# Key loop with a 257th probability column and a two-part context product, self stage and feed-forward fronts moved into the stages ahead

## The chip, the core and the metric

The kernel runs on one core of one Trainium2 chip. The metric is device microseconds for one execution of the whole program; the engines are TensorE (PE; its weight loads are PEld), VectorE (DVE), ScalarE (ACT), GpSimd (POOL) and SyncE (SP), whose queue issues all DMAs.

## What is computed

One block of a transformer on 64 contexts of 32 tokens (2048 tokens, 512 features): cross attention to a context of 257 rows, self attention over each 32 tokens, and a feed-forward net with rounded weights and activations, each on a layer norm of the running sum. Cut to what matters here:

```python
kv_c = kv @ W_kvc                                   # 257 x 512 by 512 x 128, per context
scores = (q_nope . k_nope + q_rope . k_rope) * scale   # 16 heads, a window of 9 keys per token
attn = softmax(where(good, scores, NEG))            # over 257 keys
x = x + (attn . v) @ W_o                            # cross attention
x = x + self_attention(layernorm(x))                # 16 heads of 32, causal
x = x + bitlinear(silu(gate) * up, w_down)          # gate, up = bitlinear(layernorm(x), w)
# bitlinear: activations to 8 bits by the row's maximum, weights to -1, 0, 1 by their mean
```

## The kernel before, in words

The program is four blocks one after another; at the end of a block all engines meet. Within a block each engine has its own list of instructions, written out by hand, and semaphores order them. First and last rounds are unrolled, the middle is a hardware loop.

**Query stage** (to 200 us). Layer norm of 16 tiles of 128 tokens, then products of the weights, made while the raw weights lie in the buffer `qn_st`. ScalarE copies each fp32 weight to fp32r (`L368` to `L370`), VectorE subtracts the copy from the original (`L305` to `L307`), so that a product of two fp32 values is made of three fp32r products (`SPLIT`). `wkvc` (512 x 128) is loaded as it is, in fp32.

**Key stage** (209 to 896 us), a loop over 64 contexts, called slots here. In slot n TensorE makes, in this order, the rotary keys (`L889`, three matmuls of 258 columns), the turned keys (`L897`), half the scores (`L902`), turns the probabilities of n-2 (`L926`), part of an out product (`L948`), the other scores (`L913`, `L914`, `L902`), the latent keys of slot n+1 (`latent_keys`, `L879`: four fp32 matmuls of 257 columns, straight from the loaded context `cx`, which the trace shows as eight records) and the values of n-2 (`L939`). VectorE adds the mask to the scores with their maximum (`L717`), joins it with the 257th key's mask and scales (`L721`, `nb`); ScalarE takes the exponentials with their sums (`L798`) and that of the 257th key alone (`L800`, `e_last`); VectorE adds the two (`L706`, `tot`) and inverts; GpSimd scales the probabilities (`L641`), makes the masks (`L629`, `L630`) and the low parts of the queries (`L635`, `L637`). SP loads the next context when `kv_done` has counted the product that read its buffer (`L591`). At the end SP stores the last tile of `x_mid` and waits for all stores.

**Self stage** (896 to 1182 us), a loop over 16 tiles. Ahead of it SP loads two tiles of x, the four weights `Sq`, `Sk`, `Sv`, `So` and the other 14 tiles (`L1091` to `L1096`). ScalarE and VectorE split each weight in a high and a low part (`L1339`, `L1271`, `L1343`, `L1274`). Only after the fourth low part does SP load the first raw feed-forward weights, which VectorE turns to -1, 0, 1 (`negatives` `L1222`, `ternary` `L1228`), and VectorE starts tile 0 (`L1277`). Per tile TensorE makes q, k, v (`L1367`), turns them (`L1428`, `L1432`), turns the next tile (`L1375`), makes scores (`L1398`), values (`L1386`) and the out product (`L1410`). The scores and the values share four banks of PSUM, so `value_product` waits for the scores' copies (`L1381`). ScalarE copies scores and values in four pieces each (`L1301`, `L1313`).

**Feed-forward stage** (1182 to 1397 us), a loop over 16 tiles. Its front is a chain of small steps for tile 0, then for tile 1: statistics (`L1558`), norm (`L1568`), maximum (`L1571`), scales, rounding on ScalarE (`L1642`) and GpSimd (`L1539`), turning (`L1687`), copy (`L1647`); only then does the first gate product (`L1714`) run. The chain reads

```python
                pe.wait_ge(set_s, 4)
                turn_x(0)
                pair(0)
```

## Time and profile before

| | us |
|---|---|
| median of 3 runs | 1398.46 (1396.93 to 1399.88) |
| the profiled execution, its own time | 1399.23 |
| its span, first to last instruction | 1397.4 |
| mean granted clock of TensorE, share of full | 0.973 |
| TensorE busy | 1301.5 (93%) |
| VectorE busy | 982.7 (70%) |
| ScalarE busy | 776.3 (56%) |
| GpSimd busy | 624.9 (45%) |

The time outside the span is 1.8 us. A matmul's record is longer than the distance to the next one, since matmuls are pipelined: costs are read from the starts of records. A bracket at a row's end gives the engine's idle time just ahead of it and what ended it; "x6" means that six instructions are merged in the row.

### The profile page before, as it was taken

The numbers are of one execution on the slowest core, as the hardware profiler recorded it, in microseconds if no ns is written. First come the engines' busy times: TensorE is split into PE (matmuls) and PEld (weight loads), VectorE is DVE, ScalarE is ACT, GpSimd is POOL, SyncE is SP. The second block draws the span as 40 slices with busy tenths as digits, with TensorE's granted clock in tenths as the row PEclk, the third lists the DMA queues.
The fourth block names the chain that finished last, engine by engine and source line by source line (L and its number), as shares of the span: only waits on it lengthen the run. The fifth ranks groups of instructions, "written<-read, shape, count | busy, mean of one in ns | idle before, by whom it ended". The sixth has DMA issues, their size and how long they took to land. (4 is left out here: it accounts for less than half of the span.)

```text
span 1397.4 us, 25412 instructions
## 1 busy us (share of the span) xinstructions
PE 1301.5 (93%) x8130; PEld 1044.1 (75%) x8130; DVE 982.7 (70%) x2665; ACT 776.3 (56%) x1682; POOL 624.9 (45%) x527
## 2 busy tenths in 40 slices
PE   7899978899999999999999999669999995899997
PEld 6688866788898888888888888457787873444443
DVE  6643325877777777777777776279999993788884
ACT  3434435666666666666666665125455553566664
POOL 1123325655655556556455564024554552344332
PEclk9999998999999999999999999879999997999999
DMA  7524545444443444444444441341111100000000
GB/s 239 202 106 189 233 196 166 135 139 123 135 145 119 141 134 128 141 126 139 134 128 144 124 131 58 137 188 61 54 45 49 63 23 1 9 23 23 15 23 31
DMA packets 95623, 153.63 MB, mean 110 GB/s; under 512 B 9168, under 2 KB 67408, under 8 KB 93520
## 3 DMA queue, kind: packets, MB, share of 16 engines
q1 hardware_dynamic: 95568, 152.92, 32.8%
q8 instruction: 32, 0.52, 0.2%
q14 instruction: 23, 0.19, 0.0%
HBM read 119.33 MB, written 33.55 MB: 109 GB/s over the span
## 5 line engine op out<-in xcount | busy, mean ns | idle before, releaser
L641 POOL TENSOR_TENSOR pr<-pr,rinv 128x1024 f32<-128x1024 f32 x64 | 121.2, 1894 | 273.7 <-ACT dist L806 265.7
L948 PE MATMUL ps<-wvo,yt 128*128 128x512 f32 x768 | 208.6, 409 | 1.6 <-DVE yt L701 1.6
L798 ACT ACTIVATE pr<-pr,nb 128x256 f32<-128x256 f32 x256 | 127.2, 498 | 122.5 <-DVE nb L721 122.5
L948 PEld LDWEIGHTS ps<-wvo,yt 128*128 128x128 f32 x768 | 144.4, 188 | 33.5 <-DVE yt L701 2.0
L1367 PE MATMUL s_ps<-self_wqkv,s_xnt 128*128 128x512 f32 x576 | 145.3, 406 | 2.7 <-ACT s_xnt L1294 1.4
L879 PE MATMUL ps<-cx,wkvc 128*128 128x257 f32 x512 | 124.1, 384 | 8.7 <-PEq L170 8.7
L1367 PEld LDWEIGHTS s_ps<-self_wqkv,s_xnt 128*128 128x128 f32 x576 | 108.1, 192 | 30.6 <-ACT self_wqkv L1339 1.7
L902 PE MATMUL ps<-kvt,qn 128*128 128x256 f32 x768 | 128.8, 290 | 0.0
L692 DVE TENSOR_TENSOR pt<-ps,pt 128x512 fp32r<-128x512 f32 x128 | 88.3, 691 | 53.0 <-ACT pt L825 51.0
L939 PE MATMUL ps<-pt,kvr 128*128 128x512 f32 x384 | 111.8, 426 | 0.3 <-ACT pt L825 0.2
L879 PEld LDWEIGHTS ps<-cx,wkvc 128*128 128x128 f32 x512 | 93.9, 192 | 20.3 <-issue 8.9
L902 PEld LDWEIGHTS ps<-kvt,qn 128*128 128x128 f32 x768 | 105.4, 191 | 0.0
L717 DVE CUSTOM_DVE_ANT_0 pr<-ps,mask 128x256 f32<-128x256 f32 x256 | 97.0, 420 | 11.3 <-issue 8.1
L635 POOL TENSOR_TENSOR qn<-qn_l,qn 128x512 fp32r<-128x512 f32 x64 | 83.0, 1296 | 17.8 <-ACT qn L791 12.8
L248 POOL TENSOR_TENSOR ln_buf<-ln_buf 128x512 f32<-128x512 f32 x32 | 41.3, 1292 | 106.0 <-DVE ln_buf L334 106.0
L706 DVE TENSOR_TENSOR tot<-rsum,e_last 128x4 f32<-128x4 f32 x64 | 62.6, 979 | 35.1 <-ACT e_last L800 35.1
L825 ACT CAST pt<-ps 128x512 fp32r<-128x512 f32 x128 | 75.2, 589 | 17.0 <-PE ps L926 17.0
L939 PEld LDWEIGHTS ps<-pt,kvr 128*128 128x128 f32 x384 | 71.8, 188 | 16.4 <-DVE pt L692 0.9
L637 POOL TENSOR_TENSOR qrt<-qr_l,qrt 64x512 fp32r<-64x512 f32 x64 | 82.3, 1287 | 0.4 <-ACT qrt L793 0.4
L811 ACT CAST kvr<-ps 128x512 fp32r<-128x512 f32 x64 | 37.4, 585 | 72.6 <-PE ps L897 72.6
L394 ACT COPY qn_st<-ps_q 128x512 f32<-128x512 f32 x64 | 37.6, 588 | 71.4 <-PE ps_q L487 71.4
L331 DVE TENSOR_TENSOR ln_buf<-ps_q,tq 128x512 f32<-128x512 f32 x32 | 22.1, 692 | 77.9 <-PE ps_q L476 53.2
(206 smaller groups left out, 3220.4 us busy)
## 6 DMA issues: line engine op xcount, KB each, us to landing
cx<-in_ctxT SPq DMA_DIRECT2D x64, 514.0 KB, 3.4
qn_d<-qn_st SPq DMA_DIRECT2D x8, 2048.0 KB, 6.3
qn_l<-qn_d SPq DMA_DIRECT2D x128, 128.0 KB, 2.6
qr_l<-qr_d SPq DMA_DIRECT2D x128, 128.0 KB, 2.8
wch<-in_Wffn SPq DMA_DIRECT2D x64, 192.0 KB, 2.8
wraw<-in_Wffn SPq DMA_DIRECT2D x16, 768.0 KB, 4.7
qr_d<-ln_buf SPq DMA_DIRECT2D x16, 512.0 KB, 4.8
ln_buf<-in_x SPq DMA_DIRECT2D x16, 256.0 KB, 4.6
```

Source lines behind the costliest of these rows:

```text
L635: pool.tensor_tensor(qn[:, u, 1, :], qn_l[:, u, :], qn[:, u, 0, :].bitcast(F32), ALU.subtract).then_inc(qnl_s, 1)
L637: pool.tensor_tensor(qrt[0:R, u, :], qr_l[0:R, u, :], qrt[0:R, u, :].bitcast(F32), ALU.subtract).then_inc(qrl_s, 1)
L641: pool.tensor_tensor(pr[:, u], pr[:, u], rinv[:, u, :].rearrange("p (a b) -> p a b", b=1).to_broadcast([P, 4, LM]), ALU.mult).then_inc(pr_ ...
L692: last = dve.tensor_tensor(pt[:, 1, k, :], (PT0, PT1)[k], pt[:, 0, k, :].bitcast(F32), ALU.subtract)
L717: last = dve.tensor_tensor_reduce(pr[:, u, g, :], S[:, g, :], mask[:, u, 0:LM], 1.0, 2 * NEG, ALU.add, ALU.max, mx[:, g:g + 1])
L798: act.activation(pr[:, u, g, :], pr[:, u, g, :], ACT.Exp, bias=nb[:, u, g:g + 1], scale=XSCALE, accum_out=rsum[:, u, g:g + 1])
L825: act.copy(pt[:, 0, k, :], (PT0, PT1)[k]).then_inc((t0_cp, t1_cp)[k], 1)
L879: last = pe.matmul(KV[:, 0:LK], wkvc[:, c, :], cx[:, u, c * LK:(c + 1) * LK], start=(c == 0), stop=(c == DC - 1))
L902: pe.matmul(S[:, g, :], qn[:, u, a, g * P:(g + 1) * P], kvt[:, b, 0:LM], start=(i == 0), stop=False)
L939: last = pe.matmul(OB, kvr[:, r, a, k, :], pt[:, b, k, :], start=(i == 0), stop=(i == 5))
L948: last = pe.matmul(CB, yt[:, ty, b, k, :], wvo[:, a, head(k), :], start=(k + i == 0), stop=(k == H - 1 and i == 2))
L1367: last = pe.matmul(bank, xnt[:, a, c, :], wqkv[:, b, i, c, :], start=(k + c == 0), stop=(k + c == 2 + DC - 1))
```

## The change

In the **key stage** the mask of the 257th key is written as a 257th column beside the scores, the mask and maximum step starts from it and gives the bias at once, and the exponentials run over 257 columns; `e_last`, `smask`, `mx` and `tot` are gone. Each loaded context is split: ScalarE copies it to fp32r, GpSimd subtracts (1028 columns each), and `latent_keys` is twelve fp32r matmuls of 258 columns. `wkvc` is split in the query stage. SP loads a context when `context_low` has read its buffer.

A staging buffer `e.stage` lies through all stages. At the key stage's end SP loads the self weights into it, and VectorE and GpSimd do the norm of the first tile; the wait for the stores of `x_mid` moves into the self stage. There VectorE no longer waits for the fourth weight, which it splits inside tile 0, and SP loads raw feed-forward weights after the third.

In the last tiles of the **self stage** the front of feed-forward tiles 0 and 1 is done beside the attention; the values of tile 14 go to other banks; the copies of the last scores and values are shared by ScalarE and VectorE.

Core of the diff:

```diff
+                dve.tensor_tensor(wkvc[:, 1].rearrange("p c n -> p (c n)"), wkvc_st,
+                                  wkvc[:, 0].rearrange("p c n -> p (c n)").bitcast(F32), ALU.subtract)
...
+                act.copy(wkvc[:, 0].rearrange("p c n -> p (c n)"), wkvc_st)
...
-                            sp.wait_ge(kv_done, n - 1)
+                            sp.wait_ge(cxl_s, n - 1)
                             sp.dma_start(cx[:, u, :], ctxT[bass.ds(n, 1), :, :].rearrange("a p n -> (a p) n")).then_inc(cx_in[u], 16)
                             sp.wait_ge(qnl_s, n - 1)
                         for g in range(2):
@@ -619,16 +738,32 @@
                     load(p)
                 store_mid(TILES - 3, 1)
                 load_residual(TILES - 1, 1)
+                sp.dma_start(e.raw(0), Sq.rearrange("p c n -> p (c n)")).then_inc(e.w_in[0], 16)
+                sp.wait_ge(xm_out, 16)
+                sp.dma_start(e.xn0[:], x_mid[:, 0, :]).then_inc(e.w_in[0], 16)
+                sp.wait_ge(qnl_s, B)
+                sp.wait_ge(qrl_s, B)
+                sp.dma_start(e.raw(1), Sk.rearrange("p c n -> p (c n)")).then_inc(e.w_in[1], 16)
+                sp.wait_ge(wpart_s, B)
+                sp.wait_ge(nb_s, B)
+                sp.dma_start(e.raw(2), Sv.rearrange("p c n -> p (c n)")).then_inc(e.w_in[2], 16)
                 store_mid(TILES - 2, 0)
+                sp.wait_ge(t1_done, B)
+                sp.dma_start(e.raw(3), So.rearrange("p c n -> p (c n)")).then_inc(e.w_in[3], 16)
                 store_mid(TILES - 1, 1)
-                sp.wait_ge(xm_out, 16 * TILES)
...
+                def context_low(m, u):
+                    pool.wait_ge(cxh_s, m + 1)
+                    pool.tensor_tensor(cxs[:, u, 1, :, 0:LK], cx[:, u, :].rearrange("p (c n) -> p c n", c=DC),
+                                       cxs[:, u, 0, :, 0:LK].bitcast(F32), ALU.subtract).then_inc(cxl_s, 1)
...
                 def window(s):
-                    pool.tensor_scalar(mask[:, s % 2, :], dist[:, s % 2, :], LOOKBACK ** 2 / 4 + 0.5, NEG, ALU.is_gt, ALU.mult)
-                    pool.tensor_scalar(smask[:, s:s + 1], dist[:, s % 2, LM:LK], LOOKBACK ** 2 / 4 + 0.5, XSCALE * NEG,
-                                       ALU.is_gt, ALU.mult).then_inc(mask_s, 1)
+                    u = s % 2
+                    pool.tensor_scalar(mask[:, u, :], dist[:, u, 0:LM], LOOKBACK ** 2 / 4 + 0.5, NEG, ALU.is_gt, ALU.mult)
+                    pool.tensor_scalar(pr[:, u, :, LM:LK], dist[:, u, LM:LK].rearrange("p (a b) -> p a b", a=1).to_broadcast([P, 4, 1]),
+                                       LOOKBACK ** 2 / 4 + 0.5, -XSCALE * NEG, ALU.is_gt, ALU.mult).then_inc(mask_s, 1)
...
-
+                        if not (lastp and s >= 6):
+                            context_low(n + 2, s % 2)
+
+                pool.memset(e.power[:], -0.5).then_inc(e.set_s, 1)
+                for u in range(2):
+                    pool.tensor_copy(cxs[:, u, :, :, LK:LK + 1], ident[:, 0:2 * DC].rearrange("p (a c n) -> p a c n", a=2, n=1))
+                context_low(0, 0)
                 queries_low(0, 0)
                 pool.wait_ge(dist_s, 1)
                 window(0)
+                context_low(1, 1)
                 pair(0)
...
+                def inverse(m, u):
                     dve.wait_ge(exp_s, m + 1)
-                    dve.tensor_tensor(tot[:], rsum[:, u, :], e_last[:, u, :], ALU.add).then_inc(rinv_s, 1)
-                    dve.wait_ge(rinv_s, 2 * m + 1)
-                    dve.reciprocal(rinv[:, u, :], tot[:]).then_inc(rinv_s, 1)
+                    dve.reciprocal(rinv[:, u, :], rsum[:, u, :]).then_inc(rinv_s, 1)
 
...
-                        last = dve.tensor_tensor_reduce(pr[:, u, g, :], S[:, g, :], mask[:, u, 0:LM], 1.0, 2 * NEG,
-                                                        ALU.add, ALU.max, mx[:, g:g + 1])
-                    last.then_inc(s_read, 1)
-                    dve.wait_ge(s_read, n + 1)
-                    dve.tensor_scalar(nb[:, u, :], mx[:], mask[:, u, LM:LK], -XSCALE, ALU.max, ALU.mult).then_inc(nb_s, 1)
+                        last = dve.tensor_tensor_reduce(pr[:, u, g, 0:LM], S[:, g, :], mask[:, u, :], -XSCALE, pr[:, u, g, LM:LK],
+                                                        ALU.add, ALU.min, nb[:, u, g:g + 1])
+                    last.then_inc(nb_s, 1)
...
                 dve.tensor_reduce(wsum[:, 0:3], wpart[:], AX.X, ALU.add)
+                dve.wait_ge(e.w_in[0], 32)
+                self_norm_stats(dve, e, e.xn0[:], 0)
+                self_norm(dve, e, e.xn0[:], e.xn0[:], 0)
                 residual(TILES - 1, 1, 8 * TILES)
...
+                def context_high(m, loads, u):
+                    act.wait_ge(cx_in[u], loads)
+                    after(act, kv_done, m - 1)
+                    act.copy(cxs[:, u, 0, :, 0:LK], cx[:, u, :].rearrange("p (c n) -> p c n", c=DC)).then_inc(cxh_s, 1)
+
...
 
-                def exps(m, u, s):
+                def exps(m, u):
                     act.wait_ge(nb_s, m + 1)
                     for g in range(4):
-                        act.activation(pr[:, u, g, :], pr[:, u, g, :], ACT.Exp, bias=nb[:, u, g:g + 1],
-                                       scale=XSCALE, accum_out=rsum[:, u, g:g + 1])
-                    act.activation(e_last[:, u, :], nb[:, u, 0:4], ACT.Exp, bias=smask[:, s:s + 1]).then_inc(exp_s, 1)
+                        last = act.activation(pr[:, u, g, :], pr[:, u, g, :], ACT.Exp, bias=nb[:, u, g:g + 1],
+                                              scale=-1.0, accum_out=rsum[:, u, g:g + 1])
+                    last.then_inc(exp_s, 1)
 
...
                     after(pe, kvt_s, m)
-                    for c in range(DC):
-                        last = pe.matmul(KV[:, 0:LK], wkvc[:, c, :], cx[:, u, c * LK:(c + 1) * LK],
-                                         start=(c == 0), stop=(c == DC - 1))
+                    for i, (a, b) in enumerate(SPLIT):
+                        for c in range(DC):
+                            last = pe.matmul(KV[:, 0:LK + 1], wkvc[:, a, c, :], cxs[:, u, b, c, :],
+                                             start=(i + c == 0), stop=(i == 2 and c == DC - 1))
                     last.then_inc(kv_done, 1)
...
                 sp.dma_start(x_all[:, 0:2, :], x_mid[:, 0:2, :]).then_inc(x_in, 16)
-                for i, src in enumerate((Sq, Sk, Sv)):
-                    sp.dma_start(raw[:, i, :], src.rearrange("p c n -> p (c n)")).then_inc(w_in[i], 16)
-                sp.dma_start(ts[:], tab_s).then_inc(t_in, 16)
-                sp.dma_start(wo_raw, So.rearrange("p c n -> p (c n)")).then_inc(o_in, 16)
+                sp.dma_start(ts[:], tab_s).then_inc(x_in, 16)
+                sp.wait_ge(xm_out, 16 * TILES)
                 sp.dma_start(x_all[:, 2:TILES, :], x_mid[:, 2:TILES, :]).then_inc(x_rest_in, 16)
...
-                sp.wait_ge(wl_s, 4)
+                sp.wait_ge(wl_s, 3)
...
+                pool.wait_ge(wl_s, 4)
+                pool.tensor_copy(f.identb, ident[:]).then_inc(f.set_s, 1)
+                front_quantise(pool, f, 0)
+                pool.wait_ge(last_cp, 1)
                 mask_scores(TILES - 1)
+                front_rsqrt(pool, f, 1)
+                values_low(TILES - 2)
                 scale_probs(TILES - 1)
-                values_low(TILES - 2)
                 values_low(TILES - 1)
+                front_quantise(pool, f, 1)
...
                         if more:
                             norm_stats(n + 1)
-                        after(dve, wt_s, n)
-                        negatives(n, u, 16 * p + 16)
+                        else:
+                            front_stats(dve, f, x_all[:, 0, :], 0)
+                        if not start:
+                            after(dve, wt_s, n)
+                            negatives(n, u, 16 * p + 16)
                         if more:
                             norm(n + 1, 1 - u)
+                        else:
+                            dve.wait_ge(wl_s, 4)
...
+                        if start:
+                            weights_low(3, wo)
+                            negatives(n, u, 16)
                         ternary(n, u)
...
+                        if not more:
+                            front_scale(dve, f, wsc, 0, 0)
...
-                                      wqkv[:, 0, i, :, :].rearrange("p c n -> p (c n)").bitcast(F32), ALU.subtract).then_inc(wl_s, 1)
-                dve.wait_ge(wh_s, 4)
-                dve.tensor_tensor(wo[:, 1].rearrange("p c n -> p (c n)"), wo_raw,
-                                  wo[:, 0].rearrange("p c n -> p (c n)").bitcast(F32), ALU.subtract).then_inc(wl_s, 1)
-                dve.wait_ge(t_in, 16)
-                dve.wait_ge(wl_s, 4)
...
+                dve.wait_ge(sc_done, TILES)
+                for b in (2, 3):
+                    last = dve.tensor_copy(*scores_block(b))
+                last.then_inc(last_cp, 1)
+                front_stats(dve, f, x_all[:, 1, :], 1)
                 softmax_front(TILES - 1)
                 softmax_back(TILES - 1)
                 turn_probs(TILES - 1)
                 residual(TILES - 2)
+                dve.wait_ge(av_done, TILES)
+                dve.wait_ge(ol_s, TILES - 1)
+                for h in (2, 3):
+                    last = dve.tensor_copy(*values_block(h))
+                last.then_inc(last_cp, 1)
+                front_norm(dve, f, x_all[:, 1, :], 1)
+                front_scale(dve, f, wsc, 1, 1)
                 residual(TILES - 1)
 
...
-                    for b in range(TB):
-                        r = slice(32 * b, 32 * b + 32)
-                        last = act.copy(pr[r, :, :].rearrange("p (g h) k -> p g h k", g=G), SB[r, :, :, b, :])
+                    for b in range(2 if isinstance(n, int) and n == TILES - 1 else TB):
+                        last = act.copy(*scores_block(b))
                     last.then_inc(sc_cp, 1)
...
+                        else:
+                            act.wait_ge(f.set_s, 3)
+                            front_round(act, f, 0)
...
                 scores(TILES - 1)
+                values(TILES - 2, True)
                 exps(TILES - 1)
-                values(TILES - 2)
+                act.activation(warm[:], f.magic[:], ACT.Silu)
+                front_copy(act, f, FXT, 0)
                 values(TILES - 1)
+                front_round(act, f, 1)
 
...
-                value_product(TILES - 2, 0)
-                out_product(TILES - 2, (v_cp, TILES))
+                pe.wait_ge(res_s, TILES - 2)
+                value_product(TILES - 2, 0, OTHER_BANKS)
+                pe.wait_ge(of_s, TILES - 1)
+                pe.wait_ge(f.set_s, 4)
+                front_turn(pe, f, FXT, 0)
+                out_product(TILES - 2, (of_s, TILES - 1))
+                pe.wait_ge(sc_cp, TILES)
+                pe.wait_ge(last_cp, 1)
                 value_product(TILES - 1, 1)
                 out_product(TILES - 1, (res_s, TILES - 1))
 
...
-                act.wait_ge(set_s, 4)
-                act.activation(sg[:, 0, 0:1], magic[:], ACT.Silu)
-                round_x(0)
-                copy_x(0)
-                round_x(1)
...
-                pe.wait_ge(set_s, 4)
-                turn_x(0)
```

`front_stats`, `front_norm`, `front_scale`, `front_round`, `front_quantise`, `front_turn` and `front_copy` are the steps of the feed-forward front as they were (`L1557` to `L1581`, `L1639` to `L1647`, `L1683`), now functions that both stages call; `self_norm_stats`, `self_norm` and `self_rsqrt` are those of `L1165` to `L1179` and `L1113`.

## Rows read from the trace of the kernel before

**Rows 1.** the page's slices: TensorE's granted clock in tenths, 40 slices of 34.9 us.

```profile
PEclk9999998999999999999999999879999997999999
```

**Rows 2.** a window of the key loop: busy us (instructions) of PE, PEld, DVE, ACT, POOL.

```profile
500.00:600.00 100.00, 100.00 (x612) 89.67 (x611) 75.10 (x249) 65.11 (x175) 55.91 (x49) 1.00 0.42 130
```

**Rows 3.** timeline of TensorE over one slot: start us, us, instruction.

```profile
607.62 1.90 PE L879 MATMUL ps<-cx,wkvc 128*128 128x257 f32 x8
609.17 1.75 PE L939 MATMUL ps<-pt,kvr 128*128 128x512 f32 x6
...
612.15 0.53 PE L889 MATMUL ps<-kvt,wkr 128*128 128x258 f32 x3
612.51 0.45 PE L897 MATMUL ps<-identr,kvt 128*128 128x128 f32 x4
...
617.96 1.90 PE L879 MATMUL ps<-cx,wkvc 128*128 128x257 f32 x8
```

**Rows 4.** timeline of ScalarE, then GpSimd, in the same slot.

```profile
606.44 0.63 ACT L793 CAST qrt<-qr_l 128x512 fp32r<-128x512 f32 x1
608.90 0.51 ACT L798 ACTIVATE pr<-pr,nb 128x256 f32<-128x256 f32 x1 [1.83 <-DVE nb L721]
...
606.21 1.89 POOL L641 TENSOR_TENSOR pr<-pr,rinv 128x1024 f32<-128x1024 f32 x1 [4.33 <-ACT dist L806]
...
610.93 1.30 POOL L637 TENSOR_TENSOR qrt<-qr_l,qrt 64x512 fp32r<-64x512 f32 x1
```

**Rows 5.** all instructions of line 706: ns least/median/most.

```profile
L706 DVE TENSOR_TENSOR tot<-rsum,e_last x64: 161/1035/1123, 224.4 to 869.5; 128x4 f32<-128x4 f32 x64
```

**Rows 6.** timeline of VectorE, then TensorE, in the query stage.

```profile
69.22 3.20 DVE L319 TENSOR_TENSOR wn<-ps_q,wn 128x512 fp32r<-128x512 f32 x5
...
69.96 5.37 PE L453 MATMUL ps_q<-qn_st 128*64 128x128 f32 x32 [3.28 <-DVE wn L319]
```

**Rows 7.** timeline of TensorE, the key stage's first product.

```profile
208.78 3.77 PE L879 MATMUL ps<-cx,wkvc 128*128 128x257 f32 x8 [8.68 <-PEq L170]
```

**Rows 8.** what the fold matmul of line 910 waited for: us, times.

```profile
  ACT kps L815: 5.5, 10
```

**Rows 9.** timeline from key to self stage: VectorE, ScalarE, GpSimd.

```profile
893.26 0.69 DVE L726 TENSOR_TENSOR xres<-ps,xres 128x512 f32<-128x512 f32 x1 [11.14 <-PE ps L948]
...
896.38 0.10 POOL L1110 MEMSET s_power<- 128x1 f32 x1 [24.50 <-POOLq L582]
...
903.02 1.90 ACT L1339 CAST self_wqkv<-wt 128x2048 fp32r<-128x2048 f32 x1 [22.10 <-DMA wt<-in_Sq]
...
906.12 6.69 DVE L1271 TENSOR_TENSOR self_wqkv<-wt,self_wqkv 128x2048 fp32r<-128x2048 f32 x3
913.59 2.29 DVE L1274 TENSOR_TENSOR self_wo<-wraw,self_wo 128x2048 fp32r<-128x2048 f32 x1 [0.78 <-ACT self_wo L1343]
...
922.84 1.28 DVE L1222 TENSOR_SCALAR wneg<-wraw,half 128x512 bf16<-128x512 f32 x3 [5.75 <-DMA wraw<-in_Wffn]
...
931.55 0.69 DVE L1183 TENSOR_TENSOR s_xnt<-s_ps,s_xnt 128x512 fp32r<-128x512 f32 x1 [1.46 <-ACT s_xnt L1294]
```

**Rows 10.** timeline from self to feed-forward stage: VectorE, ScalarE, TensorE.

```profile
1146.49 0.69 DVE L1193 TENSOR_TENSOR s_rc<-s_ps,ts 128x512 f32<-128x512 f32 x1 [2.22 <-PE s_ps L1367]
...
1182.73 0.69 DVE L1558 BATCH_NORM_STATS2 f_stats<-x_all 128x6 f32<-128x512 f32 x1 [0.32 <-PEq L1088]
...
1164.29 2.34 ACT L1313 COPY s_of<-s_ps 32x512 f32<-32x512 f32 x4
...
1161.07 1.17 PE L1386 MATMUL s_ps<-s_pt,s_v 32*128 32x128 f32 x32 [2.66 <-ACT s_pr L1301]
1167.33 5.49 PE L1410 MATMUL s_ps<-self_wo,s_ot 128*128 128x512 f32 x12 [5.09 <-ACT s_ot L1317]
...
1177.33 4.36 PE L1410 MATMUL s_ps<-self_wo,s_ot 128*128 128x512 f32 x12 [3.12 <-ACT s_ot L1317]
...
1190.02 1.89 PE L1714 MATMUL f_g<-wt,f_xqt 128*128 128x512 bf16 x4 [0.68 <-ACT f_xqt L1647]
```

410 lines of the change are left out of this document (214 added, 196 removed).

## The prediction

> **What bounds the kernel now.** I read the granted clock over the span first, then busy time by stretch, then one stretch of each stage in order of time. The clock is full but for three dips, at the end of the query stage, around 900 us and around 1180 us [rows 1]: these are the joints between the stages, where TensorE has idled. In the key loop TensorE is busy for 100 of 100 us, VectorE for 75, ScalarE for 65 and GpSimd for 56 [rows 2]. One slot is the distance between two latent key products, 617.96 - 607.62 = 10.34 us [rows 3]. Here only what TensorE itself does counts, as long as the others keep up. At the joints it is the reverse: chains of waits on loads, ScalarE and VectorE bound the time.
>
> **Latent keys, in each slot.** The fp32 product holds the array from 607.62 to 609.17, 1.55 us for four matmuls. The three fp32r matmuls of 258 columns of line 889 take 612.51 - 612.15 = 0.36 us, 0.120 each [rows 3]. Twelve make 1.44 us: 0.11 less per slot. The product of the first slot stands at the start, so 63 slots count: **-7.0 us**. Bounds: one column per cycle at the full 2.4 GHz would be 258 / 2.4 = 0.1075 us, 1.29 for twelve, -16.4 us. On the other side each matmul has a weight load of its own, and loads keep their port busy for 89.67 us in 611 [rows 2], 0.147 each; twelve at that rate are 1.76 us, +13 us. I take the 0.120, since those matmuls have the same form, width and load for each.
> The Trainium skill (TensorE: Matmul & The Clock Gate, Back-to-back issue gap) gives an isolated matmul at full clock N / 2.4 + 2.5 ns, 110 ns here. By it the loop would give -14.5 us and the sum would be near 1358; the row of line 889 says 0.120, and by that I go.
>
> **What feeds it.** ScalarE's copy of 1028 columns lies between its 2048 in 1.90 us [rows 9] and its 512 in 2.34 / 4 = 0.585 [rows 10]: 1.03 us. It stands behind the rotary query copy, which ends at 607.07, and ahead of the exponentials at 608.90, before which ScalarE idles 1.83 us [rows 4]. VectorE's separate bias step (about 0.25 us) is gone, so they could start at 608.65; the copy ends near 608.1. Cover left: 0.5 us. The exponential `e_last` goes too. GpSimd's subtraction of 1028 columns is priced by its 1024 in 1.89 us: 1.95 us. It follows the low queries that end at 612.23 and is done at 614.2; TensorE wants it at 617.96, 3.8 us later. GpSimd idles 4.33 us per slot [rows 4], of which 2.4 stay. SP's load of a context now waits for that subtraction. It is behind the same queue as before (queries, rotary queries, feed-forward chunk), and the copy that reads it comes a slot later: nothing. The joined 257th column costs ScalarE one element in 257. The addition of line 706 goes: it takes 161 ns at best and 1035 ns in the middle [rows 5], and whoever waits behind it on VectorE gains. In the full slots that is nobody on TensorE's path: nothing. In ten early slots the fold matmul waited for that chain, 5.5 us in all [rows 8]. Between 0 and -5.5 I take **-2.5 us**, since another wait (the rotary low part) follows closely.
>
> **Query stage.** ScalarE copies 512 more columns (0.58) and VectorE subtracts them (3.20 / 5 = 0.64) ahead of the splits on which line 453 waits 3.28 us [rows 6]. Partly they overlap: **+1.1 us** (0 to 1.25). The `wkvc` load only changes its target.
>
> **Start of the key stage.** The first product starts at once, at 208.78 [rows 7]. Now ScalarE's copy (1.03), three small GpSimd instructions (0.1) and the subtraction (1.95) come first: +3.1 us. At the low clock twelve narrow fp32r matmuls may win back up to 0.9 of the 3.77 us. The chain key, rotary, scores hangs on it: **+2.6 us** (2.2 to 3.1).
>
> **Key stage's end.** SP issues five more DMAs (four weights, one tile) ahead of the last two stores, each behind a wait that should end before the last out product begins, at 893.26 - 11.14 = 882 us [rows 9]; the last store waits for VectorE at 893.95 anyway. VectorE's norm of tile 0 with GpSimd's power, about 2.4 us, lies in the 11.14 us in which VectorE waits for the last out product [rows 9]. Nothing; without that cover it would cost 2.4.
>
> **Start of the self stage.** Before: VectorE ends at 893.95 and the next block begins at 896.38, as SP waits for the stores. Line 1339 waits for its weight until 903.02. The three low parts run from 906.12 and the fourth to 915.88. Then 5.75 us pass until raw weights land. From 922.84 to 930.09 VectorE does negatives, norm, both ropes and ternary, 7.25 us. It waits 1.46, and the low part of tile 1 ends at 932.24 [rows 9]. After: a joint without a DMA takes 0.32 us [rows 10] and SP's issue as much, so ScalarE copies the first weight at 894.5, to 896.4. Tokens copy 0.6, VectorE's low part 0.7: 897.7. Three low parts 6.7: 904.4. Mean, four small steps: 905.0. Statistics of tile 1 take 1.2 (915.88 to 922.84 - 5.75 [rows 9]), the power 0.6: 906.8. The 7.25: 914.05. Fourth low part 2.3: 916.3. Low part of tile 1: 917.0. That is 932.2 - 917.0 = **-15.2 us** (-12.5 if a load is late, -17 if TensorE's clock rises early). The load of 14 tiles starts at about 896.5, once the stores have landed, and the raw weights at 904.4, 8 us ahead of their reader. Next bound: VectorE itself.
>
> **End of the self stage.** Before the last tile's rope VectorE idles 2.22 us [rows 10]. Statistics and norm of feed-forward tile 0, 1.1 + 1.25 us, fill it: 0.1 late, and it is caught, since TensorE has work queued until 1158.4. The values of tile 14 waited 2.66 us for the scores' copies, to 1161.07, and now start at 1158.4. ScalarE rounds tile 0 (0.8), makes two copies (1.2) to 1159.9, then eight smaller ones, of which four cost 2.34 as now and four about 0.25 each, to 1163.1, and the cast (0.6). The out product starts at 1163.7 instead of 1167.33. From there to the next one at 1177.33 it was 10.0; two of four copies go to VectorE, -1.2. The last starts at 1172.5 and ends near 1176.9, not 1181.7: **-4.8 us**. These products run at the low clock (5.49 and 4.36 us for twelve [rows 10]); an earlier rise would give up to 4 us more, a longer queue on ScalarE (Silu table, 1.3 us, beside free time) up to 3 less.
>
> **Feed-forward front.** From 1182.73 to 1190.02, 7.3 us [rows 10], the chain goes: **-7.2 us**. Rounding of tile 1 is done 1 us before the end.
>
> **Sum.** +1.1 + 2.6 - 2.5 - 7.0 - 15.2 - 4.8 - 7.2 = -33.0 us against the profiled execution's 1399.2 (a span of 1397.4 and 1.8 around it): 1366.2. The median of the runs lies 0.8 below that execution, so **1365.5 us**.
>
> **Rivals.** *The key loop gives nothing back or loses.* Twelve weight loads at 0.147 bound the product. For: the load port is 90% busy [rows 2]. Against: line 889 has a load for each matmul at 0.120. In the middle of the bounds, +0.1 per slot, 1365.5 + 7 + 6.5 = 1379. Chance 0.15.
> *More is won.* The product runs at a column per cycle (-9.4 more), or the clock stays up at the joints (-3 to -4). For: both are bounded only by rows at other places. Time 1356, chance 0.18. The rule of the Trainium skill above (same page and section) falls here, with its 1358.
> *Slower: GpSimd becomes the bound of the key loop.* Its work per slot is 10.34 - 4.33 = 6.0 us, 7.95 with the subtraction. If the strided subtraction took over 4.3 us instead of 1.95, every slot would be as long as GpSimd's list. Outside the loop about 26 us are gained, so it decides from +0.41 per slot, a subtraction of 4.8 us. At 5.3 us it is +0.95 per slot, +60: 1399.2 - 26 + 60 = 1433. Against: 1024 columns in 1.89. Chance 0.02.
> *The early loads are not early*, because something in SP's queue holds them past the block's end: then only the joint (2 us) is won of the 15.2, 1379. Against: every wait in front of them is for work of the key loop or of tile 14, ahead of 882 us. Chance 0.04.
> The forecast itself: 0.61.
>
> **Numbers.** The range 1353.5 to 1379 takes in the forecast with its bounds, the second rival, the fourth and half of the first, 0.86 of the chance. About 0.2% (2.8 us) is what a measurement of this kernel can tell from no change. Faster by more: all but the slow rival and a remainder where several terms miss, 0.97; within: 0.01; slower: 0.02.
>
> **What would show it.** Line 889's twin, the latent key product, should hold the array 1.44 us, the slot be 10.23 us and TensorE busy for 100 of 100 us; a wait there for GpSimd's low context would speak for the slow rival. The exponentials should start within 0.3 us of where they do in the slot. The self stage's tile 1 should get its low part 23 us after the last residual of the key stage, not 38.3. The first gate product should start about 1 us after the last self residual. The forecast is wrong if the slot is longer than 10.34 us, or if any joint shows a wait on a DMA longer than 2 us.

## The result, and the profile after

The changed kernel takes 1351.46 us (median of 4 runs, 1349.16 to 1351.97), the kernel before 1398.17 beside it. The ratio is 0.9661, 95% interval 0.9648 to 0.9673: 47 us faster. The prediction was 1365.5 with a range down to 1353.5. The direction was right; the gain was 14 us larger than forecast and lies below the range. The profiled execution took 1351.11 (span 1349.3, mean granted clock 0.983). TensorE is busy for 95% of the span (93% before), ScalarE 61%, GpSimd 57%, VectorE 68%.

The two traces are laid side by side at points that both have. Each difference is after less before; the fourth column is what the stretch since the last point won or lost, the fifth what the forecast had for it.

| point | before | after | difference | stretch | forecast |
|---|---|---|---|---|---|
| first latent product | 208.78 | 213.66 | +4.88 | +4.9 | +4.2 |
| second | 219.90 | 225.34 | +5.44 | +0.6 | -0.5 |
| tenth | 297.69 | 296.44 | -1.25 | -6.7 | -3.4 |
| last key residual ends | 893.95 | 877.93 | -16.02 | -14.8 | -5.9 |
| low part of tile 1 ends | 932.24 | 900.88 | -31.36 | -15.3 | -15.2 |
| last tile of the self stage starts | 1143.40 | 1110.85 | -32.55 | -1.2 | 0 |
| first gate product | 1190.02 | 1142.28 | -47.74 | -15.2 | -12.0 |
| end of the span | 1397.4 | 1349.3 | -48.1 | -0.4 | 0 |

So 12.2 us of the gain beyond the forecast lie in the key loop (second product to last residual) and 3.2 at the end of the self stage.

One slot of the changed kernel, timeline of TensorE (start us, us, instruction; answers to [rows 3]):

```profile
608.49 1.61 PE L1031 MATMUL ps<-cxs,wkvc 128*128 128x258 f32 x12
609.94 1.55 PE L1091 MATMUL ps<-pt,kvr 128*128 128x512 f32 x6
611.32 1.56 PE L1100 MATMUL ps<-wvo,yt 128*128 128x512 f32 x6
...
615.06 0.60 PE L1062 MATMUL ps<-kps,fold 128*128 128x256 f32 x2
615.30 1.76 PE L1100 MATMUL ps<-wvo,yt 128*128 128x512 f32 x6
616.90 0.28 PE L1065 MATMUL ps<-krot,qrt 128*128 128x256 f32 x1
...
618.56 0.65 PE L1031 MATMUL ps<-cxs,wkvc 128*128 128x258 f32 x4
```

The slot is 618.56 - 608.49 = 10.07 us, not 10.23. From its first record to the first of the next group the product takes 1.45 us, as forecast. But the six values matmuls behind it (`L1091`, `L939` before) take 611.32 - 609.94 = 1.38 us by the same measure (1.39 in the middle of the slots), where they took 1.59 in [rows 3]. Every other group is within 0.02 us of before. Note the other out product: 1.40 us behind the values, 1.60 behind the fp32 fold. The records of the values alone, least/median/most ns, first in the slot of before, then in that of after:

```profile
L939 PE MATMUL ps<-pt,kvr x6: 392/396/582, 609.2 to 610.5; 128*128 128x512 f32 x6
```

```profile
L1091 PE MATMUL ps<-pt,kvr x6: 389/392/401, 609.9 to 611.1; 128*128 128x512 f32 x6
```

One matmul of six, the first, is 190 ns longer before. The starts of the records tell where this time belongs. The eight records of the fp32 product start 0.22 us apart, (609.15 - 607.62) / 7, but the first record of the values starts 0.02 to 0.03 us after the eighth. The end of that stretch by itself, in the kernel before:

```profile
609.15 0.38 PE L879 MATMUL ps<-cx,wkvc 128*128 128x257 f32 x1
609.17 0.81 PE L939 MATMUL ps<-pt,kvr 128*128 128x512 f32 x2
```

So the 0.19 us by which the product's last record is cut short stand in the record behind it. At the product's own pace its eight records are 8 x 0.218 = 1.74 us, not 1.55; the twelve fp32r records, 0.12 apart to the last, are 1.45. The trace of before held a comparison for this: in its last slot, where no latent keys follow, the values stand behind an fp32r matmul and take 1.40 us.

```profile
865.80 0.28 PE L914 MATMUL ps<-krot_lo,qrt 128*128 128x256 f32 x1
865.91 1.56 PE L939 MATMUL ps<-pt,kvr 128*128 128x512 f32 x6
867.31 1.04 PE L926 MATMUL ps<-ident,pr 128*128 128x128 f32 x8
```

The start of the key stage, GpSimd and then TensorE. The wait is on the low context, whose subtraction takes 2.18 us (1.95 in the forecast; 2.19 on average in the loop):

```profile
211.43 2.18 POOL L759 TENSOR_TENSOR cxs<-cx,cxs 128x1028 fp32r<-128x1028 f32 x1 [0.77 <-ACT cxs L933]
```

```profile
213.66 2.95 PE L1031 MATMUL ps<-cxs,wkvc 128*128 128x258 f32 x12 [12.01 <-POOL cxs L759]
...
225.34 1.74 PE L1031 MATMUL ps<-cxs,wkvc 128*128 128x258 f32 x12
```

VectorE from the key to the self stage (answers to [rows 9]). From the end of the last residual, 877.93, to the end of tile 1's low part, 900.88, it is 22.95 us: the 23 of the forecast, 38.3 before. The 5.75 us wait for raw weights is gone. The negatives take 2.24 us here, 1.28 in the next tile.

```profile
877.24 0.69 DVE L866 TENSOR_TENSOR xres<-ps,xres 128x512 f32<-128x512 f32 x1 [8.84 <-PE ps L1100]
...
881.75 6.68 DVE L1420 TENSOR_TENSOR self_wqkv<-stage,self_wqkv 128x2048 fp32r<-128x2048 f32 x3
...
895.93 2.24 DVE L1371 TENSOR_SCALAR wneg<-stage,half 128x512 bf16<-128x512 f32 x3
...
900.20 0.68 DVE L1332 TENSOR_TENSOR s_xnt<-s_ps,s_xnt 128x512 fp32r<-128x512 f32 x1
```

The end of the self stage, TensorE (answers to [rows 10]). The last out product takes 3.06 us, not 4.36, and the first gate 1.02, not 1.89: the clock is up.

```profile
1130.39 4.50 PE L1590 MATMUL s_ps<-self_wo,s_ot 128*128 128x512 f32 x12 [0.25 <-ACT s_ot L1490]
...
1138.17 3.06 PE L1590 MATMUL s_ps<-self_wo,s_ot 128*128 128x512 f32 x12 [2.17 <-ACT s_ot L1490]
1142.28 1.02 PE L1817 MATMUL f_g<-wt,stage 128*128 128x512 bf16 x4 [1.05 <-PEq L1243]
```

### The profile page after: what moved, and what is told of

It reads as the page before. It is cut to its first block and busy times, and to the rows that moved or that the text cites. A ratio compares the mean times of both kernels' runs of the same rounds, so it can differ in the third digit from the quotient of the medians.

```text
span 1349.3 us, 25885 instructions
## 1 busy us (share of the span) xinstructions
PE 1276.3 (95%) x8386; PEld 1037.5 (77%) x8386; DVE 919.0 (68%) x2541; ACT 825.4 (61%) x1683; POOL 763.7 (57%) x593
## 5 line engine op out<-in xcount | busy, mean ns | idle before, releaser
L776 POOL TENSOR_TENSOR stage<-stage,rinv 128x1024 f32<-128x1024 f32 x64 | 121.4, 1896 | 121.6 <-ACT stage L953 114.2
L945 ACT ACTIVATE stage<-stage,nb 128x257 f32<-128x257 f32 x256 | 127.8, 502 | 54.9 <-DVE nb L859 54.9
L759 POOL TENSOR_TENSOR cxs<-cx,cxs 128x1028 fp32r<-128x1028 f32 x64 | 140.4, 2193 | 0.8 <-ACT cxs L933 0.8
L1031 PE MATMUL ps<-cxs,wkvc 128*128 128x258 f32 x768 | 104.3, 286 | 12.0 <-POOL cxs L759 12.0
L859 DVE CUSTOM_DVE_ANT_0 stage<-ps,stage 128x256 f32<-128x256 f32 x256 | 109.6, 480 | 8.7 <-issue 8.6
L1031 PEld LDWEIGHTS ps<-cxs,wkvc 128*128 128x128 f32 x768 | 98.4, 192 | 12.2 <-POOL cxs L759 12.2
L1091 PE MATMUL ps<-pt,kvr 128*128 128x512 f32 x384 | 99.9, 395 | 0.3 <-ACT pt L972 0.2
L770 POOL TENSOR_TENSOR qn<-stage,qn 128x512 fp32r<-128x512 f32 x64 | 83.0, 1296 | 5.2 <-ACT qn L938 0.2
L827 DVE SCALAR_TENSOR_TENSOR kp<-ps,tk 128x256 f32<-128x256 f32 x64 | 31.2, 488 | 77.8 <-PE ps L1041 77.8
L772 POOL TENSOR_TENSOR qrt<-stage,qrt 64x512 fp32r<-64x512 f32 x64 | 82.1, 1282 | 0.3 <-ACT qrt L940 0.3
L515 ACT COPY stage<-ps_q 128x512 f32<-128x512 f32 x64 | 37.6, 588 | 71.4 <-PE ps_q L608 71.4
L1091 PEld LDWEIGHTS ps<-pt,kvr 128*128 128x128 f32 x384 | 67.4, 188 | 12.6 <-DVE pt L836 0.8
```

Source lines behind the costliest of these rows:

```text
L759: pool.tensor_tensor(cxs[:, u, 1, :, 0:LK], cx[:, u, :].rearrange("p (c n) -> p c n", c=DC), cxs[:, u, 0, :, 0:LK].bitcast(F32), ALU.subtr ...
L770: pool.tensor_tensor(qn[:, u, 1, :], qn_l[:, u, :], qn[:, u, 0, :].bitcast(F32), ALU.subtract).then_inc(qnl_s, 1)
L772: pool.tensor_tensor(qrt[0:R, u, :], qr_l[0:R, u, :], qrt[0:R, u, :].bitcast(F32), ALU.subtract).then_inc(qrl_s, 1)
L776: pool.tensor_tensor(pr[:, u, :, 0:LM], pr[:, u, :, 0:LM], rinv[:, u, :].rearrange("p (a b) -> p a b", b=1).to_broadcast([P, 4, LM]), ALU. ...
L859: last = dve.tensor_tensor_reduce(pr[:, u, g, 0:LM], S[:, g, :], mask[:, u, :], -XSCALE, pr[:, u, g, LM:LK], ALU.add, ALU.min, nb[:, u, g: ...
L945: last = act.activation(pr[:, u, g, :], pr[:, u, g, :], ACT.Exp, bias=nb[:, u, g:g + 1], scale=-1.0, accum_out=rsum[:, u, g:g + 1])
```

## Experiments

Diffs are against the changed kernel unless said otherwise. Times are medians of 4 or 5 runs. The question of the first four: where do the 0.2 us come from that the values took less, and what is each half of the key loop's change worth?

**The split undone, all else kept.**

```diff
-                    for i, (a, b) in enumerate(SPLIT):
-                        for c in range(DC):
-                            last = pe.matmul(KV[:, 0:LK + 1], wkvc[:, a, c, :], cxs[:, u, b, c, :],
...
+                    for c in range(DC):
+                        last = pe.matmul(KV[:, 0:LK], wkvc[:, 0, c, :], cx[:, u, c * LK:(c + 1) * LK],
```

(and the copies and subtractions for it out)

> The changed kernel with the context split alone undone: the latent product is four fp32 matmuls straight from the loaded context again, all the rest of the change stays. Theory W (a weight load does not run beside an fp32 product, so the first matmul behind one pays for its load, 0.19 us, and the split saved that as well as 0.11 in the product itself): slot 10.34 us again, product 1.55, the first matmul of the values (L1091 in the changed kernel) has a record of about 580 ns instead of 389, and the six take 1.59 instead of 1.38. With 62 slots at +0.27, the query stage 1.5 shorter and the start of the key stage 2.5 shorter: 1351 + 17 - 4 = 1364. Rival R (the values became faster through something else in the change, such as the 257th column or fewer copies on ScalarE, and the split saved only the 0.11 that was forecast): slot 10.18, values 1.38, 1351 + 7 - 4 = 1354.

1367.81 us, ratio to before 0.9778 (0.9745 to 0.9810). One slot of its timeline:

```profile
604.94 1.90 PE L1004 MATMUL ps<-cx,wkvc 128*128 128x257 f32 x8
606.49 1.76 PE L1064 MATMUL ps<-pt,kvr 128*128 128x512 f32 x6
608.09 1.55 PE L1073 MATMUL ps<-wvo,yt 128*128 128x512 f32 x6
```

The product takes 1.55, the values 1.60, the slot 10.35. The extra 0.2 us came back with the fp32 product alone, so rival R falls. The kernel also divides the early slots: from the third to the eighth product they last 9.35 us before, 8.85 here, 8.56 in the changed kernel. The 257th column's side gives 0.5 per slot there, the split 0.3.

**A 2-column matmul ahead of the values**, once in fp32, once in fp32r, to see whether the type of the matmul before makes the first one slow.

```diff
                             after(pe, yl_s, m)
+                            pe.matmul(OB[:, 0:2], fold[:], ident[:, 0:2], start=True, stop=True)
```

> The changed kernel with one fp32 matmul of 2 columns (constant operands) put ahead of the first matmul of the values in each slot, into a region that the values overwrite. Theory W: the values' first matmul pays for its load again, its record near 580 ns, and the slot grows by 0.19 plus the small matmul itself, estimated at 0.1 from two halves of a 128-column fp32 transpose at 0.11: 10.07 + 0.3 = 10.37, total about 1351 + 18 = 1369. Rival R (no such exposed load; what made the values slow in the kernel before was the size of the fp32 product or its operands from the context buffer): the slot grows by the small matmul alone, 0.1 or less, total 1357 at most, record of the first values matmul 390 ns.

> The control to the run before: the same 2-column matmul at the same place, but in fp32r. Theory W: no exposed load behind it; the slot grows by 0.07 at most (a 128-column fp32r transpose takes 0.073 with its load), total 1351 + 4 = 1355, record of the first values matmul 390 ns. Rival R expects the same as for the fp32 one within 0.05 per slot.

1365.73 and 1356.09 us. Timelines, fp32 first:

```profile
605.48 0.28 PE L1087 MATMUL ps<-ident,fold 128*128 128x2 f32 x2
605.62 1.64 PE L1092 MATMUL ps<-pt,kvr 128*128 128x512 f32 x6
```

```profile
602.44 0.17 PE L1087 MATMUL ps<-identr 128*128 128x2 f32 x1
602.47 1.65 PE L1092 MATMUL ps<-pt,kvr 128*128 128x512 f32 x6
```

Neither expectation was met. The slots grow by 0.23 and 0.09 us, but in both kernels the first values matmul has a record of 475 to 483 ns: 0.08 more than behind a wide fp32r matmul, whichever type stands before it. That two columns are too few to cover a weight load would fit this, but no run takes it apart. What the pair does show is that time can stand in the record of the matmul behind the one that causes it. A wide matmul came next.

**A 256-column fp32 matmul ahead of the values.**

```diff
+                            pe.matmul(OB[:, 0:LM], fold[:], tk[:, 0:LM], start=True, stop=True)
```

> The 2-column matmuls did not tell fp32 from fp32r: behind either the first matmul of the values had a record of 480 to 500 ns, 0.1 more than 390, since two columns cover no load. Here the matmul put ahead of the values is fp32 and 256 columns wide, like the fold. Theory W (the load that follows does not run beside an fp32 matmul, however wide): the record of the first matmul of the values is 580 ns, and the slot grows by 0.24 for the matmul itself (the fold takes that) and 0.19 for the load: 10.07 + 0.43 = 10.50, total 1351 + 27 = 1378. Rival (what matters is only how long the matmul before runs, and 256 columns in fp32 are long enough): record 390 ns, slot 10.31, total 1366.

1378.27 us, ratio 0.9850 (0.9830 to 0.9871):

```profile
605.58 0.59 PE L1087 MATMUL ps<-tk,fold 128*128 128x256 f32 x2
605.83 1.75 PE L1092 MATMUL ps<-pt,kvr 128*128 128x512 f32 x6
607.41 1.56 PE L1101 MATMUL ps<-wvo,yt 128*128 128x512 f32 x6
```

0.25 for the matmul, 1.58 for the values, the longest record 585 ns, and the total 27 us up. These are the numbers of theory W, but the run doesn't prove its mechanism. The reading by the starts of the records gives the same sum: two records at 0.215 are 0.43 us, of which the matmul's own row shows 0.25.

The kernel before tells the two apart, at a place where narrower fp32 matmuls stand ahead of fp32r ones: the 128-column transposes of the self stage. TensorE, and then the records of the out product behind them:

```profile
1017.55 0.60 PE L1432 MATMUL s_ps<-ident,s_qk 128*128 128x128 f32 x4
1017.99 0.60 PE L1375 MATMUL s_ps<-ident,s_xn 128*128 128x128 f32 x4
1018.35 1.89 PE L1410 MATMUL s_ps<-self_wo,s_ot 128*128 128x512 f32 x7
```

```profile
L1410 PE MATMUL s_ps<-self_wo,s_ot x12: 393/398/489, 1018.3 to 1021.0; 128*128 128x512 f32 x12
```

The transposes start (1017.99 - 1017.55) / 4 = 0.11 us apart, and the out product starts 0.03 us after the last of them: 0.08 us of that last one are missing. The record behind is 0.09 us longer (489 ns, 398 in the middle). Theory W has 0.19 there, "however wide"; the length of the fp32 record ahead gives 0.08. So W falls in its mechanism: the fp32 matmul costs its full records, and the last one is cut short in the trace.
The Trainium skill (TensorE: Matmul & The Clock Gate, Step-by-step: what each phase is for) says that TensorE pulls the next weight load ahead of the matmul in flight. The trace agrees, behind fp32 matmuls too: in the kernel before, the load for the first values matmul starts at 609.15 with the last fp32 record and is over at 609.34, before that record's 0.22 us are.

```profile
609.15 0.19 PEld L939 LDWEIGHTS ps<-pt,kvr 128*128 128x128 f32 x1
```

**The 257th column undone, the split kept.** Separate bias step, `e_last` and the addition `tot` are back.

```diff
-                    dve.reciprocal(rinv[:, u, :], rsum[:, u, :]).then_inc(rinv_s, 1)
+                    dve.tensor_tensor(tot[:], rsum[:, u, :], e_last[:, u, :], ALU.add).then_inc(rinv_s, 1)
+                    dve.wait_ge(rinv_s, 2 * m + 1)
+                    dve.reciprocal(rinv[:, u, :], tot[:]).then_inc(rinv_s, 1)
```

> The changed kernel with the 257th probability column alone undone (separate bias step, separate exponential and addition, masks as before). Forecast's theory: nothing in the full slots, since TensorE is busy for 100 of 100 us, and the early slots lose what the shorter chain gave there, 2.5 us by the forecast, up to 5 by the trace: slot 10.07, total 1353.5 to 1356. Rival: ScalarE has only 0.74 us of idle time ahead of the exponentials in a slot of the changed kernel, and the extra exponential (about 0.25) and the later start (0.25 for the bias step) eat it up, so that the slot becomes longer than 10.07: at +0.1 per slot 1360.

1456.44 us, ratio 1.0417 (1.0399 to 1.0434): 105 us slower than the changed kernel and 58 slower than before. Neither theory had that. VectorE, GpSimd and TensorE in one slot:

```profile
609.25 3.25 DVE L853 TENSOR_TENSOR tot<-rsum,e_last 128x4 f32<-128x4 f32 x1 [0.79 <-ACT e_last L955]
612.54 0.18 DVE L855 RECIPROCAL rinv<-tot 128x4 f32<-128x4 f32 x1
```

```profile
609.04 1.29 POOL L775 TENSOR_TENSOR qrt<-stage,qrt 64x512 fp32r<-64x512 f32 x1
610.30 2.18 POOL L763 TENSOR_TENSOR cxs<-cx,cxs 128x1028 fp32r<-128x1028 f32 x1
```

```profile
613.75 0.48 PE L1070 MATMUL ps<-kps,fold 128*128 128x256 f32 x1 [1.37 <-ACT kps L970]
```

The addition of 4 elements starts while GpSimd subtracts the rotary queries and ends at 612.50, 0.02 us after GpSimd's next instruction, the context's subtraction, has ended at 612.48. The key chain on VectorE stands behind it, and TensorE waits 1.37 us at the fold. In the kernel before the same line took 161 ns at best and 1035 in the middle [rows 5]. There it stands beside the rotary query subtraction alone, which ends at 610.93 + 1.30 = 612.23 [rows 4]; the addition ends 0.02 us later:

```profile
611.20 1.05 DVE L706 TENSOR_TENSOR tot<-rsum,e_last 128x4 f32<-128x4 f32 x1 [0.49 <-ACT e_last L800]
```

**The same, with an addition that reads one tile.** Against the kernel just told:

```diff
-                    dve.tensor_tensor(tot[:], rsum[:, u, :], e_last[:, u, :], ALU.add).then_inc(rinv_s, 1)
+                    dve.tensor_reduce(tot[:], sums[:, u], AX.X, ALU.add).then_inc(rinv_s, 1)
```

> The run without the 257th column, 1456 us, showed its addition of two 4-element tiles on VectorE lasting 3.2 us, to the end of GpSimd's subtraction for the context. This kernel is that one with the addition written as a reduction over one tile that holds both terms. Theory P (a VectorE instruction that reads two tiles of SBUF waits while GpSimd goes from one instruction to the next; one with a single SBUF input does not): the reduction takes 0.2 us, the slot falls from 11.6 us to 10.1, the total from 1456 to 1353 to 1361. Rival (any VectorE instruction at that place waits for GpSimd, or the whole chain of the separate exponential is what costs): the reduction takes over 1 us too and the total stays above 1400.

1355.45 us, ratio 0.9693 (0.9674 to 0.9713). Line 853, all 64:

```profile
L853 DVE TENSOR_REDUCE tot<-sums x64: 160/161/165, 231.2 to 855.6; 128x4 f32<-128x8 f32 x64
```

One instruction, with the same operands in another layout, is worth 101 us. The slot is 10.05 us and the third to seventh 8.57, both as in the changed kernel. The kernel is still 4.0 us slower than the changed one: 2.0 of them lie in the second slot (10.14 against 8.18 us), the rest was not traced. So nearly all of the 257th column's worth was to take this addition out of the way: without that, the context split would have made the kernel slower than before.
The Trainium skill (SBUF — State Buffer, Who interferes with whom) says it: a VectorE instruction with two SBUF inputs contends with a GpSimd instruction that reads SBUF, a `tensor_reduce` never. The trace agrees, 3180 ns in the middle against 161.

**GpSimd's subtraction made twice**, for the slow rival of the prediction.

```diff
+                        pool.tensor_tensor(e.stage[:, 0:DC * LK].rearrange("p (c n) -> p c n", c=DC),
+                                           cx[:, u, :].rearrange("p (c n) -> p c n", c=DC),
+                                           cxs[:, u, 0, :, 0:LK].bitcast(F32), ALU.subtract)
```

> The changed kernel with GpSimd's subtraction for the context made twice in each slot but the last eight (the first result goes to a scratch area). Theory (GpSimd has 1.94 us of idle time per slot left, and the second subtraction takes 2.19): GpSimd's list becomes 10.32 us long and bounds the slot, total 1351 + 0.25 x 55 = 1365; the slot of the slow rival would begin here. Rival (GpSimd idles for another reason, and what follows its subtraction is needed sooner than a whole slot later): TensorE waits for the low context or the probabilities already at less, slot 10.5 or more, total 1375 or more.

1370.36 us, ratio 0.9795 (0.9767 to 0.9823). GpSimd no longer idles:

```profile
608.91 2.21 POOL L761 TENSOR_TENSOR stage<-cx,cxs 128x1028 f32<-128x1028 f32 x1
611.08 2.21 POOL L764 TENSOR_TENSOR cxs<-cx,cxs 128x1028 fp32r<-128x1028 f32 x1
613.24 1.90 POOL L781 TENSOR_TENSOR stage<-stage,rinv 128x1024 f32<-128x1024 f32 x1
```

The slot is 10.25 us, GpSimd's list from end to end: the bound changes where its idle time ends, as the theory had it. The total is 5 us above that theory's; it left out the early slots, which from the fourth product on last 10.2 us as well, not 8.56.

**The self weights loaded late**, at the start of the self stage; tile 0 is still made ready in the key stage.

> The changed kernel with the four self weights loaded only at the start of the self stage again, behind its first two loads (tile 0 is still made ready in the key stage). Theory: the step was worth what TensorE and ScalarE now wait for these loads: in the kernel before, the first weight's high part ended 903.02 + 1.9, some 11 us after the last residual of the key stage, in the changed kernel about 4 us after it; so the low part of tile 1 comes 7 to 9 us later (30 to 32 us after the last key residual, not 23) and the total is 1359. Rival (the loads are fast enough to be hidden, and moving tile 0's norm and the joint without the wait for the stores made the gain): less than 2 us, 1353.

1358.14 us, ratio 0.9709 (0.9681 to 0.9736). ScalarE waits for the first weight until 886.22, and tile 1's low part ends 31.5 us after the last key residual (908.37 - 876.82). Loading early gives 8.6 of the 15.3 us of this stretch, 6.7 in the median.

```profile
886.22 1.90 ACT L1516 CAST self_wqkv<-stage 128x2048 fp32r<-128x2048 f32 x1 [22.43 <-DMA stage<-in_Sq]
```

**The last copies of the self stage on ScalarE alone.**

```diff
-                    for h in range(2 if ends else 4):
+                    for h in range(4):
```

(the same for the scores, and VectorE's copies out)

> The changed kernel with one step of the self stage's end undone: the copies of the last tile's scores and values all on ScalarE again. The step was put down for 1.2 us. Theory C (a longer idle of TensorE at the end costs the clock as well): TensorE idles 3 us instead of 2.17 ahead of the last out product, which then runs at the low clock (4.4 us instead of 3.06 for its twelve), and so does the first gate product (1.9 instead of 1.02); total +3.5, 1355. Rival (the clock held for another reason, and only the copies count): last out product still 3.06, total +1.2, 1352.7.

1354.84 us, ratio 0.9680 (0.9655 to 0.9706). TensorE, then windows of 5 us of this kernel and of the changed one (busy us of PE, PEld, DVE, ACT, POOL, then the granted clock):

```profile
1130.79 5.49 PE L1580 MATMUL s_ps<-self_wo,s_ot 128*128 128x512 f32 x12
...
1140.48 5.49 PE L1580 MATMUL s_ps<-self_wo,s_ot 128*128 128x512 f32 x12 [3.11 <-ACT s_ot L1480]
```

```profile
1138.00:1143.00 5.00, 2.52 (x6) 2.04 (x7) 1.40 (x6) 3.08 (x6) 2.27 (x2) 0.66 0.00 0
```

```profile
1138.00:1143.00 5.00, 3.78 (x16) 2.57 (x17) 2.13 (x8) 0.93 (x2) 2.33 (x2) 1.00 0.00 0
```

TensorE idles 4.11 and 3.11 us ahead of the two out products, where it idles 2.95 and 2.17 in the changed kernel, and both products run at the low clock. The idle time is 2.1 us more; the clock costs 5.49 - 4.50 + 5.49 - 3.06 = 3.4. These are 5.5 us in the stretch; the medians of the two kernels differ by 3.4 in all, the profiled executions by 4.2, since here the last tile starts 0.8 us earlier and some 0.5 are not accounted for. The first gate product is at the full clock even here, against the expectation.

**Three attempts to go below both kernels**, with matmuls whose result nobody reads where TensorE idles.

```diff
+                warm(16)
                 turn_h(TILES - 1)
+                warm(4)
                 down(TILES - 1)
```

> An attempt to beat the changed kernel. TensorE gets matmuls whose result nobody reads where it idles at two joints: 28 behind the query stage's last transposes, 15 ahead of the first latent product, 16 ahead of the last turning of the feed-forward stage and 4 ahead of the last down product. VectorE makes the low part of the first context in place of GpSimd. Theory: the clock stays up. The last down product takes 3.5 us instead of 6.4 (-2.9); the first latent product starts 1.0 earlier and takes 1.45 instead of 2.9, and the first slot's matmuls run at full clock, -2 to -4 more. Total 1351.4 - 6 to -8 = 1344.5. Rival: the added matmuls end late and hold up what follows, or the clock falls all the same; total 1351 to 1353.

1351.26 us, ratio 0.9659 (0.9640 to 0.9678): nothing won. The first latent product came 0.6 us later, not 1.0 earlier, but the clock did stay up: the first slot took 222.34 - 214.28 = 8.06 us, not 11.68, and the first gate came 2.8 us earlier. One tile of the feed-forward stage gave it back. VectorE and GpSimd there:

```profile
1174.82 3.97 DVE L128 TENSOR_SCALAR stage<-x_all,f_mv,f_rstd 128x512 f32 x1 [0.66 <-POOL f_rstd L107]
```

```profile
1174.91 3.60 POOL L1702 TENSOR_TENSOR f_hq<-f_h,negmagic 128x2048 bf16<-128x2048 f32 x1
```

In the changed kernel this norm takes 0.55 in every tile, as it starts 0.5 us ahead of GpSimd's rounding. Here both start within 0.1 us, and VectorE ends after GpSimd.

> The run with added matmuls at both joints kept the clock up where it was meant to (first slot and last product at the full clock) and was not faster, as in one tile of the feed-forward stage VectorE's norm (3.97 us in place of 0.55) and GpSimd's rounding of the hidden values (3.60) started within 0.1 us of each other and the tile took 17.4 us, not 12.2. This kernel has only the added matmuls at the end (12 and 4), and GpSimd's rounding waits until the norm of that tile is done, which in the changed kernel it is by itself. Theory: last down product 3.5 us in place of 6.4, start unchanged: 1351.4 - 2.9 = 1348.5. Rival: the clock falls all the same or the wait costs as much: 1351.

> The same, with the start of the key stage as well: 18 added matmuls behind the query stage (28 held the end of that stage up by 2 us), 11 ahead of the first latent product, and the low part of the first context on VectorE. Theory: first latent product at 211.5 instead of 213.66, first slot at the full clock, 5 us earlier by the second slot, no collision of VectorE and GpSimd in the feed-forward stage: 1351.4 - 2.9 - 5 = 1343.5. Rival: the key loop's later slots give the gain back, or the joint does, as before: 1348.

The first of these makes GpSimd wait for the norm and has the added matmuls at the end alone: 1348.82 us, ratio 0.9642 (0.9619 to 0.9666). The last product takes 3.63 us, not 6.42; the wait costs up to 0.07 per tile. That is 2.6 us below the changed kernel's median, though the intervals of the two ratios overlap.

```profile
1340.71 3.63 PE L1812 MATMUL f_y<-wt,f_hqt 128*128 128x512 bf16 x16 [0.24 <-ACT f_hqt L1769]
```

The second adds 18 and 11 matmuls at the start of the key stage: 1349.87 us, ratio 0.9649 (0.9625 to 0.9673), no better. TensorE idled 4.59 us between the two groups, the second ran at the low clock and ended after the context was ready; and the last out product of the key stage took 13.00 us, not 11.46. Why the out product got slower is open. The feed-forward tiles were slower too: from the first gate product to that of the last tile it took 181.9 us, against 180.0 in the changed kernel and 180.8 in the run before.

```profile
210.22 5.03 PE L1147 MATMUL ps<-wvo,identr 128*128 128x512 f32 x11 [4.59 <-PEq L288]
215.05 1.69 PE L1036 MATMUL ps<-cxs,wkvc 128*128 128x258 f32 x12
```

## Why the prediction was right in direction and too small

**Latent keys (-7.0 forecast): the step that failed.** The forecast has "The fp32 product holds the array from 607.62 to 609.17, 1.55 us". 609.17 is the first record of the values, and the product isn't over there: its eighth record had started only 0.02 to 0.03 us before, where the others are 0.22 apart. The product costs 1.74 us, 0.19 more than was put down, and the split saves 0.29 to 0.30 per slot in place of 0.11. The runs agree: with the split undone the 0.1 and the 0.2 both came back, and a 256-column fp32 matmul cost 0.44 per slot though its row shows 0.25. The price of the new product, 1.44, was right to 0.01. The 0.19 us, 61 times, are 11.6 us, the bulk of the 12.2 that the key loop won beyond the forecast; the second slot adds 2 (below), and 0.03 per slot by which other groups grew takes 2 back.

**The sum by the rule for an isolated matmul** came to about 1358, nearer the result for a wrong reason: it had the product at 110 ns per matmul. The trace has 1.45 / 12 = 0.121. By the Trainium skill (TensorE: Matmul & The Clock Gate, Back-to-back issue gap) it is 110 ns; the measurement decides.

**Ten early slots (-2.5): right.** The shorter addition gives 0.5 in each of five full slots, 2.5 us. The further 0.3 is the split's. The second slot won 2.2 us. Its scores ran at the low clock before (0.58 between 228 and 232) and don't now, 1.05 us, while the first slot lost the same kind of time: the low clock moved one slot ahead. Some 0.9 are the wait for `kps` ahead of the fold, 1.16 us before and 0.30 after, and 0.3 are the product.

**`L706` at nothing in the full slots: right for this kernel, for a reason that was not seen.** The spread from 161 to 1035 ns [rows 5] was quoted and its cause not asked. Since the change takes the line away, no term depended on it; had the split come alone, the sum would have missed by 105 us.

**What feeds it.** ScalarE idles 0.74 us ahead of the exponentials (0.5 forecast), GpSimd 1.94 per slot (2.4 forecast; the subtraction takes 2.19, not 1.95). The slow rival, with a bound at a subtraction of over 4.3 us, had the place right: 4.4 us in two pieces makes GpSimd the bound.

**Query stage and start (+3.7): +5.4.** The query stage gave 1.55, the dearer subtraction 0.2, and the first slot, forecast 0.5 shorter, was 0.6 longer, since its scores ran at the low clock; at the full clock it takes 8.06.

**Start of the self stage (-15.2): right to 0.1** as a sum. The rival of late loads was mis-sized: it left 2 us of the 15.2, and with the loads undone alone 6.7 are left in the trace (15.3 - 8.6), since the norm of tile 0 and the joint stay won.

**End of the self stage and front (-12.0): -15.2**, mis-sized. The term kept the low clock for both out products and left "an earlier rise" to the range. TensorE idles 2.95 us where it idled 5.1, and the clock came back before the last product. The run with one engine shows that the clock is most of what sharing the copies gave, 3.4 of 5.5 us in the trace.

**More is won** (1356) was the rival on the right side; its mechanisms were a column per cycle, which did not come, and a higher clock, which came at the self stage's end. The chances that the forecast names for its range add up to 0.905 (0.61 + 0.18 + 0.04 + half of 0.15), not 0.86.

## What to carry to other kernels

When a product changes its type, don't price the old one from its first record to the first of the next group. Take the distance between its own records times their number, and compare the matmul behind it with the same group in a place where something else stands ahead of it. When an instruction of a few elements takes 1 us in one place and 0.16 in another, find what runs on GpSimd meanwhile before GpSimd is given more to do; a layout that lets VectorE read one tile may be worth more than the change itself. At joints, price the idle time of TensorE twice, once as time and once as clock.

## What the runs showed of the hardware

- An fp32 matmul of 257 columns shows as two records 0.22 us apart, 0.44 us in all, where an fp32r one of 258 columns takes 0.12. The record behind the last fp32 one starts 0.03 us after it and holds the rest: 0.19 us more than elsewhere behind 256 or 257 fp32 columns (582 ns, 392 in the middle), 0.09 behind a 128-column fp32 transpose, nothing behind 258 fp32r columns.
- A VectorE addition of two SBUF tiles of 4 elements lasted 3.2 us beside two GpSimd subtractions in a row: it did not get its turn between them. A reduction of one tile took 161 ns at the same place.
- A VectorE norm of 512 columns took 3.97 us in place of 0.55 when GpSimd's rounding began 0.09 us after it.
